# Votes in one accumulated product, and places numbered within partitions, in an expert-choice router

**Profiler page.** One profiled execution on the slowest core, in us unless ns is written; L12 is line 12 of the kernel. 1 busy time (PEld: TensorE's weight loads), 2 busy tenths in 40 slices (PEclk: granted clock), 3 DMA queues, 4 the chain that ended last, 5 costly groups with the idle time before them and its releaser, 6 DMA issues. The chain is left out here.

```text
span 810.1 us, 33669 instructions
## 1 busy us (share of the span) xinstructions
PE 702.5 (87%) x13537; PEld 525.0 (65%) x13537; DVE 643.9 (79%) x1669; ACT 521.3 (64%) x1037; POOL 539.2 (67%) x534
## 2 busy tenths in 40 slices
PE   7868999999998888988999999976899889989980
PEld 3556676676676666666667666754466566779870
DVE  6868898898998878989999998886699789437650
ACT  4655787787787776777778787862465347526540
POOL 5837787887887887787888888842100047737773
PEclk9989999999999999999999999995999999989995
DMA  8951000000000100000000013000000013356520
GB/s 226 311 131 33 2 0 0 0 0 0 0 0 3 30 20 18 17 15 17 26 16 15 15 28 106 2 2 2 0 1 1 1 55 128 119 158 175 160 86 15
DMA packets 46982, 39.17 MB, mean 48 GB/s; under 512 B 12507, under 2 KB 42661, under 8 KB 46909
## 3 DMA queue, kind: packets, MB, share of 16 engines
q1 hardware_dynamic: 42812, 28.69, 13.2%
q0 software_dynamic: 4096, 9.50, 3.4%
HBM read 20.22 MB, written 18.46 MB: 48 GB/s over the span
## 5 line engine op out<-in xcount | busy, mean ns | idle before, releaser
L900 POOL TENSOR_TENSOR logit<-logit,top 128x1024 f32<-128x1024 f32 x128 | 243.7, 1904 | 38.1 <-DVE top L744 37.9
L623 ACT ACTIVATE probT<-probT_ps 128x512 f32<-128x512 f32 x256 | 139.3, 595 | 90.2 <-PE probT_ps L465 89.3
L744 DVE TENSOR_REDUCE top<-logit 128x16 f32<-128x1024 f32 x128 | 156.0, 1219 | 3.3
L465 PE MATMUL probT_ps<-cst,logit 128*128 128x128 f32 x1024 | 141.5, 282 | 10.6 <-ACT logit L618 9.5
L465 PEld LDWEIGHTS probT_ps<-cst,logit 128*128 128x128 f32 x1024 | 112.8, 143 | 44.4 <-issue 35.6
L618 ACT ACTIVATE logit<-logit 128x1024 f32<-128x1024 f32 x128 | 135.8, 1061 | 0.9 <-POOL logit L900 0.9
L478 PEld LDWEIGHTS out_ps<-v_bd,probT 128*32 128x32 f32 x8192 | 83.8, 111 | 62.8 <-issue 46.0
L478 PE MATMUL out_ps<-v_bd,probT 128*32 128x18 f32 x8192 | 97.3, 187 | 19.8 <-ACT probT L623 8.2
L1148 POOL DMA_INDIRECT slots<-record,place_i x48 | 46.7, 974 | 89.2 <-DVE record L1467 77.0
L870 POOL TENSOR_SCALAR k_bd<-k_sb,cst 128x512 f32<-128x512 f32 x128 | 86.3, 693 | 2.6 <-issue 1.1
L452 PE MATMUL score_ps<-k_bd,q_sb 32*64 32x256 f32 x2048 | 76.5, 392 | 11.4 <-issue 7.3
(11 more groups left out here) (218 smaller groups left out, 1204.9 us busy)
## 6 DMA issues: line engine op xcount, KB each, us to landing
slots<-empty SPq DMA_DIRECT2D x1, 7224.0 KB, 33.3
dense_y<-slots SPq DMA_DIRECT2D x56, 129.0 KB, 2.5
ctx_in<-in_ctx SPq DMA_DIRECT2D x16, 256.0 KB, 2.8
w<-in_L_ffn_W SPq DMA_DIRECT2D x16, 128.0 KB, 2.6
out<-x_all SPq DMA_DIRECT2D x4, 256.0 KB, 2.9
out<-dense_y POOLq DMA_INDIRECT x56, 2.7
cst<-in_cst SPq DMA_DIRECT2D x1, 852.0 KB, 6.8
slots<-record,place_i POOLq DMA_INDIRECT x48, 2.6
```

What stands on the lines that cost most here:

```text
L465: mm = pe.transpose(probT_ps[:, m, :], logit[2 * w + t][:, 2 * m:2 * m + 2, :], ident)
L623: act.activation(probT[t][:, 4 * half:4 * half + 4, :], probT_ps[:, 4 * half:4 * half + 4, :], ACT.Copy).then_inc(s_pTe, 1)
L744: dve.tensor_reduce(top[2 * w + t][:, :], logit[2 * w + t][:, :, :], AX.X, ALU.max).then_inc(s_top, 1)
L900: pool.tensor_tensor(logit[2 * w + t][:, :, :], logit[2 * w + t][:, :, :], top[2 * w + t][:, :].unsqueeze(2).to_broadcast([P, HEADS, SEQ]) ...
```

**Starting point.**

- timed runs: 809.47 us median of 3 (808.07 to 811.16)
- profiled execution: 812.02 us, span 810.1 us
- busy PE / DVE / ACT / POOL: 702.5 / 643.9 / 521.3 / 539.2 us
- granted TensorE clock, mean: 0.962
- search by digits: about 592 to 634 us
- marks, one-hot and places: about 634 to 655 us
- stores to `slots`: first starts 656.14, last 716.24 us
- first expert transpose: 721.67 us

**Reference program.**

```python
def _L0_ffn_ref(x, Wg, W1, W2):
    B, S, D = x.shape
    E = Wg.shape[1]
    T = B * S
    cap = max(1, T // E)
    xt = x.reshape(T, D)
    probs = jax.nn.softmax(xt @ Wg, axis=-1)
    pT = probs.T
    _, top_idx = jax.lax.top_k(pT, cap)
    sel = jnp.zeros((E, T), dtype=bool).at[jnp.arange(E)[:, None], top_idx].set(True)
    masked = jnp.where(sel, pT, -jnp.inf)
    assigned = sel.any(axis=0)
    tok2exp = jnp.where(assigned, jnp.argmax(masked, axis=0), jnp.argmax(pT, axis=0))
    weights = jnp.take_along_axis(probs, tok2exp[:, None], axis=1)[:, 0]
    out = jnp.zeros_like(xt)
    for e in range(E):
        gate = jnp.where(tok2exp == e, weights, 0.0)
        h = jax.nn.gelu(xt @ W1[e], approximate=False) @ W2[e]
        out = out + gate[:, None] * h
    return out.reshape(B, S, D)
# after two residual attentions:
x = x + _L0_ffn_ref(_layernorm(x), Wg, W1, W2)
```

**Change tried.** The transposition of the chosen marks becomes a product with a constant matrix of votes, 1 for each expert of the same tile less 16 on the diagonal, accumulated in PSUM from `above` and then from `tie`. A value under 0.5 marks an expert that may take the token. The threshold of ties is folded into one scalar, and the comparison and product into one operation. The one-hot of the routed tiles is written by expert, then tile; the places are numbered along the tiles within each partition by a scan of it, and its last column per expert goes through two products with 8 columns. The dense tiles' one-hot is an operation of its own. The scan of `equal` is issued ahead of `need`, the cast of token numbers ahead of the search, and PE's dense parts are divided differently among its waits. The constants grow by 128 columns.

```diff
@@ -53,7 +53,8 @@
 C_BITS = C_TOKEN + TILES
 DIGITS = 15
 C_PACK = C_BITS + 3 * (DIGITS + 1)
-C_COLS = C_PACK + ROUTED
+C_VOTE = C_PACK + ROUTED
+C_COLS = C_VOTE + P
 
 
 def constants():
...
@@ -81,7 +82,9 @@
     c[:, C_TOKEN:C_BITS] = ((place % 16) * 4 + place // 16)[None, :] * P + p[:, None]
     digit = 4.0 ** np.arange(DIGITS - 1, -1, -1)
     c[:, C_BITS:C_BITS + 3 * DIGITS] = (digit[:, None] * np.array([1, 2, 3])).reshape(1, -1)
-    c[:, C_PACK:C_COLS] = float(EXPERTS) ** (np.arange(ROUTED) % ROUND)
+    c[:, C_PACK:C_VOTE] = float(EXPERTS) ** (np.arange(ROUTED) % ROUND)
+
+    c[:, C_VOTE:C_COLS] = ((p[:, None] // EXPERTS) == (p[None, :] // EXPERTS)) - 2.0 * EXPERTS * np.eye(P)
 
     rows = np.ones((6, BLOCK * P), np.float32)
     rows[3:] = np.arange(BLOCK * P)[None, :] % 2
...
@@ -987,31 +990,28 @@
         above = sb("above", [P, HI * P])
         equal = sb("equal", [P, HI * P])
         rank = flags[:, 0, :]
-        low = flags[:, 1, :]
         tie = flags[:, 2, :]
-        chosen = sb("chosen", [P, HI * P])
         n_above = sb("n_above", [P, 1])
         need = sb("need", [P, 1])
-        before = sb("before", [P, 1])
-        allow = sb("allow", [P, TILES, E])
-        key0 = lane_sb[:, :].rearrange("p (t e) -> p t e", e=E)
-        key = lane[:, :].rearrange("p (t e) -> p t e", e=E)
+        reach = sb("reach", [P, 1])
+        key = lane_sb[:, :].rearrange("p (t e) -> p t e", e=E)
         gate = sb("gate", [P, TILES])
         hit = above[:, :].rearrange("p (t e) -> p t e", e=E)
         hit2 = equal[:, :].rearrange("p (t e) -> p t e", e=E)
         first = sb("first", [P, TILES])
-        onehot = sb("onehot", [P, TILES, E])
-        total = flags[:, 0, 0:E * PLACED].rearrange("p (e t) -> p e t", e=E)
-        runs = flags[:, 1, 0:E * PLACED].rearrange("p (e t) -> p e t", e=E)
-        excl = flags[:, 2, 0:E * PLACED].rearrange("p (e t) -> p e t", e=E)
+        onehot = sb("onehot", [P, PLACED * E])
+        of_tile = onehot[:, :].rearrange("p (e t) -> p t e", e=E)
+        dense_hit = sb("dense_hit", [P, DENSE, E])
+        runs = flags[:, 1, 0:E * PLACED]
         n_tiles_i = sb("n_tiles_i", [P, E], I32)
         n_tiles_s = sb("n_tiles_s", [P, E], I32)
         n_tiles = sb("n_tiles", [P, E])
         last_tile = sb("last_tile", [P, E])
         base2 = sb("base2", [P, E])
-        place3 = above[:, 0:E * PLACED].rearrange("p (e t) -> p e t", e=E)
-        place2 = lane_sb[:, 0:E * PLACED].rearrange("p (t e) -> p t e", e=E)
-        place1 = lane[:, 0:E * PLACED].rearrange("p (t e) -> p t e", e=E)
+        ahead = sb("ahead", [P, E])
+        place3 = sb("place3", [P, E])
+        place2 = lane_sb[:, 0:E * PLACED].rearrange("p (e t) -> p e t", e=E)
+        place1 = lane[:, 0:E * PLACED].rearrange("p (e t) -> p e t", e=E)
         place = sb("place", [P, PLACED])
         place_i = sb("place_i", [P, PLACED], I32)
         token_i = sb("token_i", [P, TILES], I32)
...
@@ -1027,8 +1027,10 @@
         lane_ps = pb("lane_ps", [P, HI, P])
         tail_ps = pb("tail_ps", [P, HI, P])
         count_ps = tail_ps[:, 0, 0:8]
+        vote_ps = [lane_ps[:, h, :] for h in range(HI)]
         rank_ps = pb("rank_ps", [P, TILES, E])
         total_ps = pb("total_ps", [P, TILES, E])
+        before_ps = total_ps[:, 0, 0:1]
 
         w1, w2 = sh["w1"], sh["w2"]
         ident = cst[:, C_IDENT:C_IDENT + P]
...
@@ -1298,25 +1300,27 @@
             pe.wait_ge(s_above, 1)
             pe.matmul(count_ps[:, 4:5], same, n_above[:, :], start=True, stop=True).then_inc(s_above_t, 1)
 
+            vote = cst[:, C_VOTE:C_VOTE + P]
+            for h in range(HI):
+                pe.matmul(vote_ps[h], above[:, h * P:h * P + P], vote, start=(h == 0), stop=False)
+
             pe.wait_ge(s_eq, 2)
-            pe.wait_ge(s_above, 2)
-            pe.matmul(count_ps[:, 5:6], cst[:, C_BEFORE:C_BEFORE + P], rank[:, HI * P - 1:HI * P],
+            pe.matmul(before_ps, cst[:, C_BEFORE:C_BEFORE + P], rank[:, HI * P - 1:HI * P],
                       start=True, stop=True).then_inc(s_before, 1)
             reached = 4 + 3 * DIGITS
             dense(reached)
-            dense(reached + 1)
             pe.wait_ge(s_chosen, 1)
             for h in range(HI):
-                mm = pe.transpose(lane_ps[:, h, :], chosen[:, h * P:h * P + P], ident)
+                mm = pe.matmul(vote_ps[h], tie[:, h * P:h * P + P], vote, start=False, stop=(h == HI - 1))
             mm.then_inc(s_sel, 1)
-            for k in range(reached + 2, reached + 8):
+            for k in range(reached + 1, reached + 6):
                 dense(k)
 
-            pe.wait_ge(s_onehot, 1)
-            pe.matmul(rank_ps[:, 0:PLACED, :], cst[:, C_LOWER:C_LOWER + P], onehot[:, DENSE:TILES, :], start=True, stop=True)
-            pe.matmul(total_ps[:, 0:PLACED, :], cst[:, C_ONES:C_ONES + P], onehot[:, DENSE:TILES, :],
-                      start=True, stop=True).then_inc(s_rank, 1)
-            for k in range(reached + 8, DENSE_PARTS):
+            pe.wait_ge(s_runs, 1)
+            last = runs.rearrange("p (e t) -> p e t", e=E)[:, :, PLACED - 1]
+            pe.matmul(total_ps[:, 1, :], cst[:, C_ONES:C_ONES + P], last, start=True, stop=True)
+            pe.matmul(total_ps[:, 2, :], cst[:, C_LOWER:C_LOWER + P], last, start=True, stop=True).then_inc(s_rank, 1)
+            for k in range(reached + 6, DENSE_PARTS):
                 dense(k)
             pe_experts(pe)
 
...
@@ -1372,6 +1376,7 @@
             digits_f = cst[:, C_BITS:C_BITS + 3 * DIGITS]
             link(dve.tensor_copy(digits[:, :], digits_f))
             dve.tensor_copy(same_half[:, :], same).then_inc(s_half, 1)
+            dve.tensor_copy(token_i[:, :], cst[:, C_TOKEN:C_TOKEN + TILES]).then_inc(s_place, 1)
             dve.memset(thr[:, :], 0).then_inc(s_thr, 1)
             dve.tensor_copy(cand[:, :], digits[:, 0:3]).then_inc(s_cand, 1)
             dve.wait_ge(s_lane, 1)
...
@@ -1407,54 +1412,49 @@
             dve.tensor_scalar(above[:, :], lane[:, :], level, None, ALU.is_gt, ALU.add,
                               accum_out=n_above[:, :]).then_inc(s_above, 1)
             dve.tensor_scalar(equal[:, :], lane[:, :], level, None, ALU.is_equal).then_inc(s_eq, 1)
+            dve.wait_ge(s_eq, 1)
+            dve.tensor_tensor_scan(rank[:, :], cst[:, C_ONES:C_ONES + 1].to_broadcast([P, HI * P]), equal[:, :], 0.0, ALU.mult, ALU.add).then_inc(s_eq, 1)
             dve.wait_ge(s_above_t, 1)
             dve.tensor_scalar(need[:, :], count_ps[:, 4:5], -1.0, float(CAP), ALU.mult, ALU.add).then_inc(s_above, 1)
-
-            dve.wait_ge(s_eq, 1)
-            dve.tensor_tensor_scan(rank[:, :], cst[:, C_ONES:C_ONES + 1].to_broadcast([P, HI * P]), equal[:, :], 0.0, ALU.mult, ALU.add).then_inc(s_eq, 1)
+            dve.wait_ge(s_above, 2)
             dve.wait_ge(s_before, 1)
             dve.wait_ge(s_eq, 2)
-            dve.wait_ge(s_above, 2)
-            link(dve.tensor_copy(before[:, :], count_ps[:, 5:6]))
-            link(dve.tensor_scalar(low[:, :], rank[:, :], before[:, :], need[:, :], ALU.add, ALU.is_le))
-            link(dve.tensor_tensor(tie[:, :], equal[:, :], low[:, :], ALU.mult))
-            dve.tensor_tensor(chosen[:, :], above[:, :], tie[:, :], ALU.add).then_inc(s_chosen, 1)
+            link(dve.tensor_tensor(reach[:, :], need[:, :], before_ps, ALU.subtract))
+            dve.scalar_tensor_tensor(out=tie[:, :], in0=rank[:, :], scalar=reach[:, :], in1=equal[:, :],
+                                     op0=ALU.is_le, op1=ALU.mult).then_inc(s_chosen, 1)
 
 
             pr = prob[:, :, :, :].rearrange("p h l e -> p (h l) e")
             dve.wait_ge(s_sel, 1)
-            sel = lane_ps[:, :, :].rearrange("p h (l e) -> p (h l) e", e=E)
-            link(dve.tensor_reduce(first[:, :], sel, AX.X, ALU.max))
-            link(dve.scalar_tensor_tensor(out=allow[:, :, :], in0=by_tile(first[:, :]), scalar=0.5, in1=sel,
-                                          op0=ALU.is_lt, op1=ALU.max))
-            link(dve.tensor_tensor(key0[:, :, :], pr, allow[:, :, :], ALU.mult))
-            link(dve.scalar_tensor_tensor(out=key[:, :, :], in0=allow[:, :, :], scalar=-1.0, in1=key0[:, :, :],
-                                          op0=ALU.add, op1=ALU.add))
+            votes = lane_ps[:, :, :].rearrange("p h (l e) -> p (h l) e", e=E)
+            link(dve.scalar_tensor_tensor(out=key[:, :, :], in0=votes, scalar=0.5, in1=pr, op0=ALU.is_lt, op1=ALU.mult))
             link(dve.tensor_reduce(gate[:, :], key[:, :, :], AX.X, ALU.max))
             link(dve.tensor_tensor(hit[:, :, :], key[:, :, :], by_tile(gate[:, :]), ALU.is_equal))
             link(dve.tensor_tensor(hit2[:, :, :], hit[:, :, :],
                                    cst[:, C_REST:C_RUN].rearrange("p (t e) -> p t e", e=E), ALU.mult))
             link(dve.tensor_reduce(first[:, :], hit2[:, :, :], AX.X, ALU.max))
-            dve.tensor_tensor(onehot[:, :, :], hit2[:, :, :], by_tile(first[:, :]), ALU.is_equal).then_inc(s_onehot, 1)
-
-
```

(36 more changed lines are left out.)

**Outcome.** Faster: a run takes 0.83% less time than it did.

The changed kernel takes 804.06 us (median of 5 runs, 803.32 to 804.67) against 809.47 us (808.07 to 811.95); the ratio is 0.9917, 95% interval 0.9901 to 0.9933. Of 809.47 us that is 6.7 us (5.4 to 8.0). The predicted time was 802.5 us. The profiled execution took 804.67 us with a span of 802.8 us; granted clock 0.970 on the mean, 0.962 before.

What follows compares the result with a forecast made beforehand. The prediction took the VectorE chain up to GpSimd's first of 48 gapless stores to bound the kernel; its savings, together about 7 us, should reach the end nearly whole, giving 802.5 us, range 800 to 806.

Steps and rivals of the forecast that it cites:

- Main cause: From the end of the digit search to the first record store: a serial VectorE chain whose shortening reaches the end nearly whole.
- The sum: Savings added up along the VectorE chain from the digit search to the first store: together about 7 us.
- scan not behind the count: Choice of experts: the scan starts about 1.1 us earlier but meets four vote products on TensorE; 0.7 us gained.
- tie in one operation: Tie stage: it loses a wide comparison (0.55) and the wide addition (0.69); 1.3 us gained.
- votes on TensorE for transpositions: Choice of experts: vote products replace transpositions on TensorE; no cost of their own was forecast, so 0.
- one operation for four: Behind the votes in the choice of experts: one operation replaces four of 0.7 us; 2.2 us gained.
- products, copy, subtraction, narrow one-hot: Numbering of places: two narrow products save 0.9 us; copy of totals and subtraction go (0.56 each); one-hot 384 wide.
- place operations and cast: End of the places stage: a wide place operation shrinks to 8 columns, places are read from SBUF, the cast moves.
- A 384-wide one-hot: Places stage: a narrower one-hot, part of 0.5 us gained together with reading places from SBUF and the moved cast.
- The followers: ScalarE's moves and TensorE's dense work must keep up; dense work ends near 713 us, before the first gathered record.
- The step on the last dense gelu: ScalarE's last dense gelu, at 713.87 us, comes some 4.5 us earlier as waits for ring buffers shrink.
- The way to the other side: Dense TensorE work ends last and the clock falls in the search or first expert tiles: 812 us; slower 0.02.

**Why the prediction came out nearly right, and which terms were mis-sized.**

**Main cause, forecast and shown.** The gain is the shorter chain of VectorE between the end of the threshold search and the first of GpSimd's 48 indirect stores. In the traces that stage shrank from 21.24 to 15.38 us, by 5.86, and the stores moved with it: first store 6.58 us earlier, last store 6.49, of which 0.73 was won ahead of the stage. The end of the span came 7.3 us earlier. With GpSimd held back before its first store by 6.7 us, against the 6.3 that the change had won there (both counted from the router's entry), and all else of the change in place, the kernel took 810.66 us, ratio to before 1.0023 (0.9999 to 1.0048): the gain was gone. Held back by 13.3 us, it took 815.88 us (1.0096).

**Both halves, as forecast.** The prediction put the larger part into the choice of experts and the smaller into the places. The votes and the tie alone gave 805.32 us (0.9954), the new places alone 805.87 us (0.9961), both together 804.06 us (0.9917). In the two traces the choice, from `above` to the gate, fell from 9.85 to 6.35 us and the places, from the gate to the naming, from 11.39 to 9.03. With the new places alone this last stretch took 9.36 us: TensorE, with its dense parts divided as before, idled for 2.42 us ahead of the two narrow products, and ran them at a granted clock of about a half. In the changed kernel the idle time there was 1.16 us and the granted clock 1.00. The new division of the dense parts has no term in the sum, and seems worth these 0.3 us; no run has it alone.

**The sum was about 1.3 us too large.** Its terms add up to 7.2 us for the stage, given as about 7; it came to 5.86. The terms, by starts in the two traces:

| step | forecast | measured |
|---|---|---|
| scan not behind the count | 0.7 | 0.58 |
| tie in one operation | 1.3 | 1.25 |
| votes on TensorE for transpositions | 0 | -0.49 |
| one operation for four | 2.2 | 2.16 |
| products, copy, subtraction, narrow one-hot | 2.25 | 1.94 |
| place operations and cast | 0.75 | 0.42 |
| together | 7.2 | 5.86 |

(The forecast had 0.9 for the products, 1.6 for copy, subtraction and a shrunk place operation, and 0.5 for reading places from SBUF, the narrow one-hot and the cast. They are split here by where they stand: 0.9, 1.2 and 0.15 in the fifth row, 0.4 and 0.35 in the sixth.) The terms that failed:

- *"Behind the votes one operation takes the place of four"* was right, but the votes themselves had no term in the sum: they were taken to cost what the transpositions cost that they replace. Four transpositions were four matmul records in 0.66 us; the four vote products run as eight records in 1.16 us. On the chain 0.49 us is lost, which the sum lacked.
- *"A 384-wide one-hot"* was priced as a shorter operation on contiguous elements, about 0.56 us, and the reduction to places was left at its 0.55 of before. They took 0.82 each, since the new layout writes the one with elements 192 bytes apart and reads the other so. In the kernel before, the sum of ranks and place offsets already read its second input 192 bytes apart, and took 0.81 us, so the price could be read beforehand; the change took this cost away and brought it back in two other operations. This is the row:

```profile
652.65 0.81 DVE L1454 TENSOR_TENSOR lane_sb<-rank_ps,above 128x384 f32<-128x384 f32 x1
```

Five added products settled it: 0.55 us contiguous and 0.56 at 8 bytes apart, but 0.86 at 32 and 0.84 at 192 bytes written, 0.82 at 192 bytes read. The Trainium skill, page "SBUF — State Buffer", section "Door 1: The DMA port swizzle", says that SBUF has lines of 16 bytes, and that full bandwidth wants at least two hits in a line. By that, float32 elements 8 bytes apart are free and those 32 bytes apart are not, as measured here.

The missing 1.3 us is so accounted for: 0.49 by the votes, 0.26 and 0.27 by the two layouts (0.82 against 0.56 and 0.55), 0.12 by the scan, the rest in small ones.

**The followers.** The forecast was that the dense work on TensorE would end about 1.6 us before the first gathered record, and not take over. It did not: it ended at 711.25 us (707.52 + 3.73) and the first transposition of a record began at 714.52. Four added matmuls (3.5 us) behind the narrow products left the kernel at 802.37 us, ratio 0.9926 (0.9903 to 0.9950). The step on the last dense gelu was mis-sized: 4.5 us earlier was forecast, 6.95 it was (713.87 to 706.92; these are the last gelu but one, and the last moved alike, from 714.67 to 707.72). The arrival of the first gathered record was forecast for 714.6 us, and the first transposition of a record began at 714.52. That this fits so well is luck, two errors that cancel: before the change it began at 720.85 us and not, as the prediction had it, at 721.6, and it moved by 6.33 us and not by 7.

ScalarE's waits for freed buffers shrank, as forecast, from 14.3 to 8.2 us in all, and TensorE felt it: before the change it idled for 2.38 us, until ScalarE's gelu at 661.96 us, which three waits for ring buffers had put back, and the next four 512-column matmul records took 3.64 us against 1.88 elsewhere:

```profile
662.59 3.64 PE L1244 MATMUL xT_ps<-dense_xT,w 128*128 128x512 f32 x4 [2.38 <-ACT dense_hT L1185]
```

The mean granted clock of 662 to 668 us was 0.72, that is, part of it at 1.2 GHz and not at 2.4. After the change it was 1.00 throughout from 648.4 to 712.2 us. Since dense work does not end last, this was worth nothing at the end.

**The way to the other side** (dense work last, with a fallen clock in the search or the first expert tiles, 812 us) did not come about. TensorE idled for 3.27 us before the experts, so dense work was not last. The clock in the first expert tiles was low in both kernels, but less so after the change: from the first expert transposition to the first scatter the mean granted clock was 0.50 over 6.77 us before and 0.71 over 5.80 us after. The prediction let this stretch move along unchanged; it gave 0.97 us. Whether the change did this is open: in the other profiled executions, all with some of the change, the stretch took 4.55 to 6.61 us. In the shortest of them, with four matmuls added to TensorE's work, TensorE had idled for 2.37 us before it and the granted clock was 1.00.

**The time.** 802.5 us was forecast, 804.06 measured. By the ratio the gain is 6.7 us (5.4 to 8.0), by the medians 5.4, by the stage in the traces 5.9. That this lies so near the forecast's 7 is partly luck: of the 7.3 us between the two spans, 0.73 us came ahead of the stage and 0.97 us in the first expert tiles, and neither was in a term of the sum, while the stage itself gave 1.3 us less than its terms. The timed runs of one kernel differ by up to 5.7 us, and the router's entry alone lay between 578.55 and 582.12 us in the profiled executions, so differences below about 1 us stay open.

**What to carry to other kernels.**

Find the engine whose stream runs without gaps to the end, here 48 stores about 1.27 us apart, and price a change by when that stream can start; shorter work elsewhere mostly adds idle time. Look at what the idle time does to TensorE's clock, though: where only the places were new, TensorE idled for 2.42 us, and the two narrow products behind it, which the chain waits for, ran at about half the full clock. Sum the serial chain in front of it operation by operation, and price each by a row with the same layout and the same kind of matmul: a product in place of a transposition, or a one-hot written across the partition, has a price of its own. Test it by giving the start of the stream back: if the gain goes away whole, nothing else carried it.

**What the runs showed of the hardware.**

- A GpSimd multiplication by a constant over 128x512 float32 took 1.51 us, while one of the same shape with a scalar from a tile took 0.69 to 0.70 in the attentions. Why is open. Most of the indirect stores started 1.26 or 1.27 us apart in every run.
- While those GpSimd operations ran, some VectorE operations grew and some did not:

```profile
647.39 0.91 DVE L1496 TENSOR_TENSOR owner<-last_tile,cst 128x448 f32<-128x448 f32 x1
648.34 0.62 DVE L1498 TENSOR_REDUCE owner<-owner 128x56 f32<-128x448 f32 x1
649.00 0.45 DVE L1499 TENSOR_SCALAR owner<-owner 128x56 f32<-128x56 f32 x1
```

These are of the changed kernel with four such operations ahead of the first store. Without GpSimd beside them they took 0.62, 0.62 and 0.19 us in the changed kernel. The Trainium skill, page "SBUF — State Buffer", section "Who interferes with whom", says that a VectorE instruction with two inputs in SBUF contends with a GpSimd one that reads SBUF, that the scalar operations can contend too, and that a reduction never does on this chip. The three rows agree. The section also says that the one that comes second is blocked until the first has finished, and here the measurement differs: the first of the three VectorE operations ran from 647.39 to 648.30 us and ended inside one GpSimd operation, from 647.03 to 648.71 us, which itself took 1.68 us instead of 1.51. Both grew, and neither waited for the other's end. In this run it cost nothing at the end, as VectorE was not what the end waited for.

- An input read from PSUM with elements 32 bytes apart cost nothing: the copy of the totals in the kernel before, which reads PSUM so and writes SBUF contiguously, took 0.56 us for 384 columns, as the contiguous operations did. This is one row of one kernel:

```profile
648.85 0.56 DVE L1443 COPY flags<-total_ps 128x384 f32<-128x384 f32 x1 [1.65 <-PE total_ps L1317]
```
